# Neighbour panels 1 to 3 of a four-layer graph kernel: another order of whole and split pieces, and of the last panel's ending

### Which function is being tuned?

```python
z = leaky_relu(_lap_mul(A, x) @ W1 + b1)           # _lap_mul(A, x) = d * (A @ (d * x)), d = 1/sqrt(rowsum A)
S = exp(-sqrt(|z_i - z_j|^2 + 1e-10) / 2)          # similarity of all pairs
S = where(rank in the row < 4, S, 0)               # the 4 nearest neighbours
out = _lap_mul(S + A, x) @ W2 + b2
x = layernorm(x + out)
# then: two-step GCN, hyperbolic layer, normalised-adjacency layer, each with residual and layer norm
```

### Which lines change?

The set of whole pieces of KNN's panels 1 to 3 changes from 0 to 8 to {0, 1, 5 to 11}; it stays at nine. The ending steps of the panel before are tied to other pieces in those panels (`BEHIND_KNN`). In KNN's first panel the last panel's NEAR steps are tied to other pieces (`BEHIND_SEARCH`): ScalarE makes the high part of piece 6 ahead of step 7 (store and move of x), and VectorE the low part of piece 6 ahead of step 8.

```diff
-WHOLE = {KNN: tuple(range(9)), GCN1: (), GCN2: (4, 5, 8, 11), HYPER: (4, 5, 8, 11), NORMED: (6, 7, 8)}
+WHOLE = {KNN: (0, 1, 5, 6, 7, 8, 9, 10, 11), GCN1: (), GCN2: (4, 5, 8, 11), HYPER: (4, 5, 8, 11), NORMED: (6, 7, 8)}
...
+BEHIND_SEARCH = {"pe": {}, "act": {0: (0, 1, 4), FIRST_SPLIT: (7,)}, "dve": {0: (0, 3, 6), FIRST_SPLIT: (8,)}}
+BEHIND_KNN = {"pe": {10: (4,), 12: (6,)}, "act": {5: (0,), 10: (5,), 15: (9, 10)},
+              "dve": {1: (0,), 3: (1,), 4: (2,), 5: (3,), 15: (8, 9, 10)}}
...
             if done == NEAR:
-                return range(4 * t, 4 * t + 4) if t < 4 else ()
+                return BEHIND_SEARCH[engine].get(t, ())
             if s == done == KNN:
-                return (t - 3,) if t >= 3 else ()
+                return BEHIND_KNN[engine].get(t, ())
```

### What did one profiled run look like?

One profiled execution on the slowest core, in us unless ns is written; L12 is line 12 of the kernel. 1 busy time (PEld: TensorE's weight loads), 2 busy tenths in 40 slices (PEclk: granted clock), 3 DMA queues, 4 the chain that ended last, 5 costly groups with the idle time before them and its releaser, 6 DMA issues.

```text
span 1627.8 us, 17825 instructions
## 1 busy us (share of the span) xinstructions
PE 1501.5 (92%) x5976; PEld 1040.8 (64%) x5976; DVE 1197.5 (74%) x1512; ACT 731.9 (45%) x560; POOL 294.4 (18%) x326
## 2 busy tenths in 40 slices
PE   0579999979999989799999999999999999999996
PEld 0344446656666646555668888877777676767775
DVE  6887617738999984646776876787867888787776
ACT  0000005626656642321346675766647667464443
POOL 0000000005666537877500000000000000000000
PEclk9979999979999999899999999999999999999999
DMA  9999766738898979799688997999979899699892
GB/s 385 421 387 367 288 229 229 275 148 319 340 350 342 358 291 397 270 378 381 256 346 319 370 365 281 366 356 362 381 270 370 331 347 350 257 369 350 347 375 89
DMA packets 84561, 529.53 MB, mean 325 GB/s; under 512 B 12512, under 2 KB 17632, under 8 KB 29856
## 3 DMA queue, kind: packets, MB, share of 16 engines
q1 hardware_dynamic: 61488, 480.28, 75.8%
q10 hardware_dynamic: 14960, 36.18, 5.8%
q0 software_dynamic: 8064, 12.47, 2.5%
HBM read 440.80 MB, written 75.50 MB: 317 GB/s over the span
## 4 chain that ended last, share of the span: by engine, by line
PE 69%; DVE 14%; issue 6%; POOL 3%; ACT 2%; DMA 2%; DVEq 0%; ACTq 0%; POOLq 0%
PE ps L1238 22%; PE ps L1244 11%; PE ps L1229 10%; PE ps L1263 9%; DVE low L773 3%; PE ps L1408 3%; POOL gathered L483 2%; DVE chunk_max L1119 2%; PE ps L1410 2%; PE ps L1409 2%; DVE a_sum L761 2%; PE ps L1191 2%; PE ps L1203 2%; ACT high L510 1%; PE ps L1272 1%
## 5 line engine op out<-in xcount | busy, mean ns | idle before, releaser
L773 DVE TENSOR_TENSOR low<-raw,high 128x2048 fp32r<-128x2048 f32 x225 | 505.5, 2288 | 159.9 <-ACT high L510 157.5
L510 ACT ACTIVATE high<-raw 128x2048 fp32r<-128x2048 f32 x225 | 422.4, 1909 | 131.3 <-PE ps L1244 62.3
L1238 PE MATMUL ps<-high,xh 128*128 128x512 f32 x964 | 310.2, 403 | 14.0 <-ACT high L510 9.3
L1238 PE MATMUL ps<-high,xl 128*128 128x512 f32 x964 | 298.9, 391 | 0.0
L1229 PE MATMUL ps<-raw,xh 128*128 128x512 f32 x632 | 277.7, 593 | 1.1 <-ACT scores L715 1.1
L1244 PE MATMUL ps<-low,xh 128*128 128x512 f32 x964 | 260.3, 392 | 8.3 <-DVE low L773 8.3
L1238 PEld LDWEIGHTS ps<-high,xh 128*128 128x128 f32 x964 | 179.6, 189 | 63.9 <-issue 16.8
L1244 PEld LDWEIGHTS ps<-low,xh 128*128 128x128 f32 x964 | 181.2, 189 | 50.3 <-DVE low L773 12.7
L1229 PEld LDWEIGHTS ps<-raw,xh 128*128 128x128 f32 x632 | 119.4, 190 | 138.3 <-issue 134.9
L1238 PEld LDWEIGHTS ps<-high,xl 128*128 128x128 f32 x964 | 181.8, 189 | 38.6
L715 ACT ACTIVATE scores<-ps 128x1024 f32<-128x1024 f32 x128 | 128.9, 1026 | 87.4 <-PE ps L1410 77.1
(11 more groups left out here) (189 smaller groups left out, 1236.3 us busy)
## 6 DMA issues: line engine op xcount, KB each, us to landing
raw<-at SPq DMA_DIRECT2D x384, 1024.0 KB, 6.1
score_rows<-scores SPq DMA_DIRECT2D x31, 2048.0 KB, 6.6
xh<-t ACTq DMA_DIRECT2D x24, 512.0 KB, 7.2
raw_held<-at SPq DMA_DIRECT2D x12, 1024.0 KB, 4.9
xr<-x_in ACTq DMA_DIRECT2D x12, 512.0 KB, 7.9
x_after<-t ACTq DMA_DIRECT2D x12, 512.0 KB, 6.9
xr<-x_after ACTq DMA_DIRECT2D x12, 512.0 KB, 6.9
scaled_rows<-t ACTq DMA_DIRECT2D x4, 512.0 KB, 6.4
```

What stands on the lines that cost most here:

```text
L510: act.activation(high[:, q % HI], raw[:, slot_of(s, q)], ACT.Copy).then_inc(hi_ready, 1)
L773: TT(low[:, slot], raw[:, slot], high[:, q % HI].bitcast(F32), ALU.subtract).then_inc(lo_ready, 1)
L1238: mm(acc(p, i * BANK, BANK), x_part[:, at_tile + j, :], chunk(high[:, q % HI, j], i), start=(q, j) == (0, 0) and x_part is xh[b], stop=False)
```

### How long did it take before?

| | before |
|---|---|
| time, median of 3 runs | 1624.3 us |
| the profiled execution | 1629.64 us, span 1627.8 us |
| mean granted TensorE clock | 0.977 |
| TensorE matmul (PE) | 1501.5 us busy, 92% |
| VectorE (DVE) | 1197.5 us, 74% |
| ScalarE (ACT) | 731.9 us, 45% |
| GpSimd (POOL) | 294.4 us, 18% |
| one high part (L510, ACT) | 1909 ns |
| one low part (L773, DVE) | 2288 ns |
| the neighbour stage | about 590 us to 811 us of the span |

### Did it help?

| | before | changed |
|---|---|---|
| median time | 1624.55 us (4 runs, 1623.6 to 1626.57) | 1638.54 us (4 runs, 1638.31 to 1641.6) |
| profiled execution | 1629.64 us, span 1627.8 us | 1638.34 us, span 1636.5 us |
| mean granted TensorE clock | 0.977 | 0.975 |
| TensorE matmul busy | 1501.5 us | 1500.6 us |

The account below looks back on a forecast made before the run. TensorE was taken to bound the neighbour stage wherever nothing is late, with the gathers setting panel 1's add. Terms -11.7 + 11.2 + 8.7 = +8.2 us, taken as +6.5, gave 1630.8 us, range 1622 to 1637.

Parts of the forecast that it names:

- panel 1, fewer pieces behind the gathers: Panel 1: four split pieces instead of seven behind the gathers, less slow clock and low-part waits; 11.7 us gained.
- panel 2: Panel 2: low part late behind a weighing waiting for x's move; 9.2 us lost against 3.6 now, +5.6 us.
- panel 3: Panel 3: the same loss as panel 2, +5.6 us, from a late low part and slow clock.
- first panel of the next stage, to its first whole piece: Next stage's first panel: three weighings ahead of its first low part; 6.8 us idle and 1.9 of clock, +8.7.
- TensorE's work stays and only waits move: Panels 1 to 3 keep nine whole and seven split pieces, so TensorE's own work is unchanged.
- the gain in panel 0: Panel 0: the earlier first high part saves some 3.5 us, which the gathers swallow.
- the landing of x's move: Panels 2 and 3: x's move lands 8.1 us after the normalised panel, and the first weighing waits for it.
- The 11.2 us: Panels 2 and 3: time from the layer norm's start, behind the last low part, to the normalised panel.
- the 25 us: Panels 2 and 3: piece 2's low part comes about 25 us after the row product; TensorE wants it after 19.6.
- The slow clock: Behind the waits in panels 2 and 3 slow matmuls cost 2 us; at the next stage's first panel 1.9.
- The second wait of 1.4 us at piece 4: Panels 2 and 3: TensorE idles 1.4 us at piece 4, besides the 5.8 us at piece 2.
- The strongest way to the other side: Moves land in 6.0 us and the clock holds: -11.7 + 3 + 4.7 = -4, 1620.3 us; no own chance given.

### Why the direction was right and the size too small

The main cause of the 14.0 us is that VectorE now waits for the DMA move of x at the start of panels 2 and 3 and of the next stage. That comes from the place of the layer norm of the panel behind. The change ties it to piece 15, behind the last low part, and puts the first weighing of the next panel ahead of that panel's first low part. The weighing writes the tile that the DMA is still moving, so VectorE, which had the low part behind it in its order, stood idle for 9.81, 9.04 and 8.85 us, and TensorE waited 9.14, 8.25 and 8.65 us for a low part. With a tile of their own for the weighed neighbours and the same order of steps (the wait for the move then stands at the layer norm of the panel behind), TensorE's three waits were 0.26, 0.19 and 0.30 us, and the kernel took 1614.65 us, 0.72% less than before, where the changed one took 0.91% more.

Point by point, against an execution of the kernel before that lies near its median (1623.61 us):

| term of the forecast | forecast | measured |
|---|---|---|
| panel 1, fewer pieces behind the gathers | -11.7 us | 695.01 to 685.32: -9.7 us |
| panel 2 | +5.6 us | 57.03 to 64.52: +7.5 us |
| panel 3 | +5.6 us | 57.09 to 64.21: +7.1 us |
| first panel of the next stage, to its first whole piece | +8.7 us | 25.4 to 36.3: +10.9 us |
| that panel's wait for the last quarter of x | not in the sum | -0.5 us |
| sum | +8.2, taken as +6.5 us | +15.3 us (spans +14.9, medians +14.0) |

- **That TensorE's work stays and only waits move was right.** Its busy time is 1501.5 and 1500.6 us.
- **Panel 1's term was right in size, and its moment partly by luck.** Against the trace that the forecast was read from, panel 1 ended 11.9 us earlier (697.21 to 685.32), where 11.7 were forecast. The 9.7 us of the table are less because the execution at the median had begun the neighbour stage's first split piece 2.1 us earlier than that trace. The forecast had the add at 662.36 us, set by the gathers, or some 2 us later since VectorE subtracts during them. It came at 663.96 us, but the last weighing was done at 661.87 us, within the 659.81 to 662.00 us of three executions of the kernel before. What made TensorE late was a wait of 3.51 us and a slow clock, as a low part stood behind a weighing that waited for gathered rows. That wait was not foreseen. With the low parts ahead of the weighings TensorE waited 4.15 us at the add instead, and panel 1 ended at the same moment: there the gathers did bind it. With only the new ties of the search's last steps (`BEHIND_SEARCH`) put into the kernel before, it took 1624.95 us, ratio 0.9996: the gain in panel 0 was lost at the add, as forecast.
- **The step that failed is the sum of waits in panels 2 and 3 and the next stage, above all the landing of x's move.** It took 8.1 us, the median of five moves at five different places. The three moves that matter landed after 11.1, 10.4 and 10.3 us, and the first of them had taken 12.0 us at the same moment in the trace of before, so a median over all places hid it. Two more terms were off, one each way. The 11.2 us from the first add of the layer norm to the normalised panel hold a low part that VectorE made in the midst of it in the kernel before (2.29 us at 739.36 us); with the layer norm behind all low parts they became 9.2 us (677.89 to 687.09). And 3.4, 11.2 and 8.1 us leave only 2.3 of the 25 us to the low part, which is the low part alone; with the weighing ahead of it these took 4.5 us from the landing on. Counted from the end of the row product (the multiplication by W2) the low part was done after 29 us instead of 25, and TensorE waited 9.14 us instead of 5.8. At the next stage it waited 8.65 us instead of 6.8. The slow clock was sized about right (2 us forecast, 1.8 and 2.4 us measured). The second wait of 1.4 us at piece 4 did not come; with the weighed neighbours in their own tile, where TensorE was not delayed ahead of it, it was there with 1.04 us. Together, +19.9 us were forecast and +25.5 us measured.
- **Taking 6.5 where the sum said 8.2 went the wrong way.** The doubt was that landings and clock were overstated; the landings were understated.
- **The trace it was read from lay 5.1 us above the median.** 4.1 us of that are TensorE's wait for the last quarter of the new x, in the next stage's first panel, and the slow clock behind it: 3.81 us there, 1.30 and 1.13 us in two further executions. This did not bend the sum, which had no such term. But the two first spans differ by only 8.7 us, close to the +8.2 of the sum, while the medians differ by 14.0.
- **The strongest way to the other side did not happen.** The moves would have had to land in 6.0 us with the clock held; none of the three that a weighing waited for landed under 10 us, and the granted clock fell to 0.50.
- **The order of the pieces is not to blame.** With the new order and the old endings the kernel took 1618.59 us, ratio 0.9965, though the add in panel 1 then waited 14.00 us. With the new endings but the low parts made ahead of the weighing it took 1623.81 us, ratio 0.9986: panels 2 and 3 ran without a wait (53.5 us), but the next stage's first low part still waited 9.97 us. That leaves the endings as the loss: 1.26% between ratios 1.0091 and 0.9965, some 20 us (each ratio to runs of the kernel before beside it).

The first of the three moves did not take longer than before (11.1 us against 12.0, and 12.2 and 11.0 in the two further executions of the kernel before). The other two did: 10.4 and 10.3 us against 8.1 and 7.1 (7.3 to 8.8 in the further executions). Why was not isolated. The 16 DMA engines were fully busy while the first was under way, but at the old places as well (a share of 0.96 and more). By the Trainium skill, "DMA: Bandwidth & Descriptors", section "Issuing engines are not separate DMA queues", transfers issued by different engines share the same 16 DMA engines and interleave. The trace agrees in so far as the 0.5 MB move took 11.1 us while 364 GB/s went through those engines.

### What carries over to other kernels?

When the ending of one block is moved later, follow the DMA it issues and ask who overwrites its source: an engine that works in order and meets that wait stops everything behind it, also work that has nothing to do with the transfer. Either put the urgent work ahead of the waiting step, or give the step a buffer of its own; the second took this kernel from 0.91% slower than before to 0.72% faster, the first only repaired the panels in which it was done. Take a DMA's landing time from the same place in the trace, or with its whole range, as a median over several places says little of one of them. Look for work that lies inside a stretch copied from the trace and will not lie there any more. And check that the trace one sums from lies at the median.

### What did the runs show of the hardware?

- GpSimd's indirect DMAs took twice as long to issue while VectorE made low parts, a subtraction of two operands in SBUF. In the changed kernel's chain of waits they took 1.90 us each up to the one at 619.94 us, while VectorE made low parts without a pause until 621.0 us, and 0.94 us when it had stopped:

```profile
619.94 1.90 POOL gathered L490
622.14 0.95 POOL gathered L490
```

  By the Trainium skill, "GPSIMD Engine Reference", section "1. Specifications", GpSimd shares its SBUF interfaces with VectorE, with contention where VectorE has two SBUF inputs. The trace agrees for the low parts, but not for every such instruction: beside an add of two SBUF tiles at 680.41 us (1.23 us) the issue took 0.94 us. Whether the low parts that the change put under the gathers make them end later does not come out of the traces: the last weighing was done at 661.87 us, and at 662.00, 659.81 and 660.48 us in three executions of the kernel before, where ten low parts lay under the gathers too.
- Behind a wait of 3.81 us a split piece's matmuls ran slow (3.11 us for 1.81 and 1.47 for 0.91, together 1.9 us), behind one of 1.30 us hardly (2.08 for 1.81). Waits of 9.14, 8.25 and 8.65 us cost 1.8, 2.4 and 2.2 us of slow matmuls, and one of 3.56 us, with the low parts ahead of the weighing, 3.2 us. So, among these waits, the price of a lost clock did not grow with their length.
